# One reduce piece moved behind a later bank in a DLRM tower kernel

## What was changed

The number of pieces behind VectorE's four banks goes from 2, 2, 0, 0 to 1, 2, 1, 0. The pieces keep their order, and nothing else is changed.

```diff
 PIECES = 4
 PIECE = S // PIECES
-PIECES_AFTER = (2, 2, 0, 0)
+PIECES_AFTER = (1, 2, 1, 0)
```

## The computation

```python
e = jnp.stack([tbl_0[ids[:, 0]], ..., tbl_38[ids[:, 38]]], axis=1)   # 512 x 39 x 16
x0 = xk = e
for idx, s in enumerate([128, 128, 128]):
    w = weights[idx].reshape(39, fk, s)
    xk = jnp.einsum('bid,bjd,ijs->bsd', x0, xk, w) + biases[idx][None, :, None]
    outs.append(xk)
z = jnp.sum(jnp.concatenate(outs[1:], axis=1), axis=-1)               # 512 x 256
h = jnp.concatenate([z, dense_ctx], axis=1)
h = jnp.maximum(h @ W_top1 + b_top1, 0.0)
h = jnp.maximum(h @ W_top2 + b_top2, 0.0)
y = h @ W_top3
```

## Where the time went without the edit

| | before |
|---|---|
| time, median of 3 | 700.32 us |
| the profiled execution: time, span | 701.3 us, 699.5 us |
| TensorE matmuls busy | 658.2 us (94%) |
| TensorE weight loads busy | 475.6 us (68%) |
| VectorE busy | 552.5 us (79%) |
| of it, tensor_reduce (256 of them) | 239.7 us |
| ScalarE busy | 493.9 us (71%) |
| GpSimd busy | 293.3 us (42%) |
| chain that ended last: TensorE, VectorE, issue | 62%, 24%, 8% |

### Its profile

One profiled execution on the slowest core, in us unless ns is written; L12 is line 12 of the kernel. 1 busy time (PEld: TensorE's weight loads), 2 busy tenths in 40 slices (PEclk: granted clock), 3 DMA queues, 4 the chain that ended last, 5 costly groups with the idle time before them and its releaser, 6 DMA issues.

```text
span 699.5 us, 11519 instructions
## 1 busy us (share of the span) xinstructions
PE 658.2 (94%) x2746; PEld 475.6 (68%) x2746; DVE 552.5 (79%) x1335; ACT 493.9 (71%) x1597; POOL 293.3 (42%) x274
## 2 busy tenths in 40 slices
PE   0689999999999999999999999999999999999998
PEld 0257676776777677677777677676777777777547
DVE  2368989898966989898965989898975989899800
ACT  2147878787855878787855978787865878689621
POOL 6778887637280553627180462728140400000000
PEclk9999999999999999999999999999999999999879
DMA  6576504040400304040310404040310400000000
GB/s 208 130 223 202 165 4 125 5 122 6 119 8 8 118 4 123 4 122 6 93 33 3 123 4 122 5 122 5 82 40 0 123 0 1 1 1 0 1 0 1
DMA packets 56958, 43.06 MB, mean 62 GB/s; under 512 B 37205, under 2 KB 40138, under 8 KB 56773
## 3 DMA queue, kind: packets, MB, share of 16 engines
q1 hardware_dynamic: 51781, 41.21, 19.7%
q0 software_dynamic: 5120, 1.29, 2.3%
HBM read 40.54 MB, written 1.94 MB: 61 GB/s over the span
## 4 chain that ended last, share of the span: by engine, by line
PE 62%; DVE 24%; issue 8%; DMA 2%; POOL 1%; SPq 1%; DVEq 1%; ACT 0%
PE x_ps L394 13%; PE bank L422 12%; PE bank L424 12%; PE bank L423 12%; DVE x L706 11%; DVE chain L727 10%; PE g_ps L445 5%; PE g_ps L435 4%; POOL emb L340 1%; DVE terms L727 1%; PE bank L465 1%; PE bank L464 1%; PE bank L469 1%; PE turn_ps L379 1%; DVE chain L725 1%
## 5 line engine op out<-in xcount | busy, mean ns | idle before, releaser
L574 ACT ACTIVATE terms<-bank,x_tokens 128x128 f32<-128x128 f32 x1472 | 451.8, 509 | 126.2 <-PE bank L424 117.1
L422 PE MATMUL bank<-w_high,x_high 128*128 128x512 f32 (+1 forms) x640 | 297.6, 465 | 13.8 <-DVE chain L727 10.3
L424 PE MATMUL bank<-w_high,x_low 128*128 128x512 f32 (+1 forms) x640 | 248.7, 389 | 0.0
L423 PE MATMUL bank<-w_low,x_high 128*128 128x512 f32 (+1 forms) x640 | 248.4, 388 | 0.0
L727 DVE SCALAR_TENSOR_TENSOR chain<-bank,x_tokens,chain 128x128 f32<-128x128 f32 x768 | 218.6, 346 | 32.5 <-PE bank L424 32.1
L706 DVE TENSOR_REDUCE x<-terms 128x32 f32<-128x800 f32 x256 | 239.7, 980 | 0.0
L223 POOL TENSOR_TENSOR pairs<-pairs,firsts 117x512 f32<-117x512 f32 x90 | 115.7, 1298 | 223.2 <-DMA pairs<-x_scratch 221.9
L422 PEld LDWEIGHTS bank<-w_high,x_high 128*128 128x128 f32 x640 | 120.1, 188 | 74.7 <-DVE chain L727 30.9
L423 PEld LDWEIGHTS bank<-w_low,x_high 128*128 128x128 f32 x640 | 120.5, 188 | 38.4 <-issue 17.3
L340 POOL DMA_INDIRECT emb<-in_tables,ids_block x130 | 125.0, 962 | 30.0 <-issue 28.9
L424 PEld LDWEIGHTS bank<-w_high,x_low 128*128 128x128 f32 x640 | 120.0, 188 | 25.8
(11 more groups left out here) (45 smaller groups left out, 187.5 us busy)
## 6 DMA issues: line engine op xcount, KB each, us to landing
pairs<-x_scratch SPq DMA_DIRECT2D x96, 234.0 KB
firsts<-x_scratch SPq DMA_DIRECT2D x16, 234.0 KB
w<-in_w SPq DMA_DIRECT2D x4, 624.0 KB, 9.4
fields_twice<-x_scratch SPq DMA_DIRECT2D x32, 78.0 KB
pairs<-x_scratch SPq DMA_DIRECT2D x32, 78.0 KB
w<-in_w SPq DMA_DIRECT2D x1, 2496.0 KB, 11.0
emb<-in_tables,ids_block POOLq DMA_INDIRECT x130
x_scratch<-emb SPq DMA_DIRECT2D x16, 72.0 KB, 2.3
```

Source lines behind the costliest of these rows:

```text
L422: nc.tensor.matmul(ps, high, w1_high[:, ws], start=True, stop=False)
L423: nc.tensor.matmul(ps, high, w1_low[:, ws], start=False, stop=False)
L424: nc.tensor.matmul(ps, low, w1_high[:, ws], start=False, stop=True).then_inc(s_y, 1)
L574: ins = nc.scalar.activation(terms[t % 2][:, :, ACT_FIELDS.index(i)], bank[k % RING][:, S * r:S * (r + 1)], ACT.Copy, scale=x0_tokens[t // ...
```

## A guess before measuring

TensorE and VectorE were taken to set the pace by turns. Tile 3's delay less tile 0's 0.9 us stall adds about 1.1 us a group, 17 us over 15 to 16 groups: 716 us, range 702 to 724.

## Timing with the edit

The changed kernel is slower by 5.2%, some 36 us where 16 were forecast.

A forecast was written before the change was run, and what follows sets the result against it.

The forecast's parts named there:

- that the sum would wait: Tile 3: VectorE idles about 0.8 us for ScalarE's x_high, so the last piece ends late and TensorE's coordinate sum starts 2.1 us later.
- a case without that wait: Strongest way to end not slower: x_high comes a piece earlier, VectorE doesn't idle, sum late by only 1.2 us; about 701 us.
- what the new order costs a group: Per group of four tiles: tile 3's delay less what tile 0 gives back, growth of about 1.1 us.
- a stall of 0.9 us that tile 0 gives back: Tile 0: TensorE's wait for VectorE, about 0.9 us, goes away because PSUM slots are freed sooner.
- nothing in tiles 1 and 2: Tiles 1 and 2 of a group: the moved piece falls into slack.
- the earlier release: Second bank: one reduce (0.93 us) leaves the place ahead, PSUM slots free sooner, TensorE's waits for VectorE (0.56, about 0.9 us) vanish.

## Review

### Why the prediction was wrong

**The main cause.** Nearly all of the loss comes from one place, tile 3 of each group. There VectorE, between its second and third bank, also takes the next group's x1_low (the rest of the layer 0 sum, for which ScalarE's x1_high must be done). The last reduce piece now ends behind this step and the third bank, and TensorE stands idle 2.3 us for it ahead of the coordinate sum, 15 times; with 9 of them its clock falls to half for some 3.4 us. With the old places of the pieces in tile 3 alone, and the new ones in all other tiles, the kernel took 695.76 us instead of 734.50.

**Right: that the sum would wait, and why.** The prediction said that ScalarE's x1_high doesn't move, so that VectorE would come to x1_low a piece early, idle there, and end the last piece late. The trace shows the idle time (0.58 us, forecast about 0.8) and the sum 1.9 us later in its tile (forecast 2.1). With x1_low put behind the last piece, so that it waits for nothing, the kernel took 704.37 us. The prediction gave 701 us for a case without that wait, but it isn't the same case: there x1_low stays ahead of the piece and the sum is 1.2 us late, while here the sum started 0.6 us later than before (6.8 us into its tile instead of 6.2).

**Right in its sum, in part by luck: what the new order costs a group.** Forecast was 1.1 us: the sum and the next tile's first bank 2.1 us later, less a stall of 0.9 us that tile 0 gives back, and nothing in tiles 1 and 2. Groups inside a block whose clock held took 38.5 us after against 37.4 before, so the total came out. Its terms did not: tile 3 grew by 1.36 us (from 8.40 to 9.76), tile 0 shrank by 0.37 (from 9.14 to 8.77), and tiles 1 and 2 together grew by 0.16 (from 19.85 to 20.01). Before the change VectorE had come to the next tile's first bank without idle time, so part of the 1.9 us stayed hidden; and tile 0 gave back less than half of its stall.

**Wrong: the forecast had no term for TensorE's clock.** The prediction priced the idle time as a delay and took every matmul behind it at full speed. In 9 of the 15 places TensorE ran some 3.4 us at half clock, which makes such a group about 1.5 us longer again. With 14 throwaway matmuls in the idle time, which let the sum start no earlier, the clock held at all 15 places and the kernel took 716.16 us, and its loop was 13.0 us shorter than that of the changed kernel. That is the step that failed: 17 us were forecast, the loop lost 32.5, and 13.0 of them are the clock. The Trainium skill, "TensorE: Matmul & The Clock Gate", section "Terms", puts the penalty at half the time spent at half clock; for 3.4 us that is an estimate of 1.7 us, and the groups here agree roughly, with about 1.5. That the 716.16 us fall on the forecast of 716 is luck: near its end this run lacked a dip of the clock that the profiles of the kernels before and after show, which is worth 5.7 us.

**Too small: the last group.** The delay itself, without the clock, cost 19.6 us in the loop, not 17. In the last group no layer 0 is left to hide behind, and the late piece delays the sum in every tile: the tile from 667.33 to 675.70 us took 8.37 us where the same tile before, from 635.13 to 642.84 us, took 7.71. The prediction counted no such term; it is worth some 2 us.

**Right, but not worth what it seemed: the earlier release.** TensorE's waits at the bank for VectorE did go away. Taken alone, with 1, 3, 0 and 0 pieces behind VectorE's four banks, that gains 12 us, 688.58 against 700.59, and tile 0 gives back its 0.9 us in full (about 8.25 us instead of 9.14). In the change most of it is spent: TensorE arrives sooner at a sum that isn't ready, and the longer idle times came with more dips of the clock (9, against 3 where two pieces stay behind the first bank and one stands behind the third, with idle times of 1.6 to 1.9 us).

**Open.** Why the clock held after 6 of 15 stalls of the same length isn't shown by any row.

### What to carry to other kernels

Work that looks movable on an engine with slack has two deadlines: when its buffers must be free, and when somebody needs its result; check the second one against the step in the loop that has another engine's input to wait for. Where a new wait of TensorE of some 2 us appears in each round, the matmuls behind it at half clock can be a term of their own in the forecast; here they cost 13.0 us beside the 19.6 of the delay. Freeing a slot earlier pays only if what TensorE comes to next is ready too.

### What the runs showed of the hardware

Idle times of 2.3 us of TensorE, once in some 40 us, were enough for its granted clock to fall to half for about 3.4 us, and they were so in 9 of 15 cases. Two places in the trace of the changed kernel, each behind such an idle time and with nearly the same transfers, differ in the clock (clock, then DMA share, are the two values ahead of the last):

```profile
117.50:121.50 4.00, 4.00 (x12) 3.07 (x11) 2.63 (x7) 1.72 (x5) 3.86 (x4) 0.57 0.50 166
157.50:161.50 4.00, 4.00 (x20) 3.29 (x19) 3.47 (x12) 2.52 (x8) 3.30 (x4) 1.00 0.54 177
```

In the same 4 us TensorE did 12 matmuls in the one and 20 in the other. Idle times of 1.6 to 1.9 us, with two pieces behind the first bank and one behind the third, came with a dip in 3 of 15 cases. Idle times of 0.9 to 1.2 us, with x1_low put behind the last piece, came with none in the loop of the one execution that was profiled. Matmuls whose result nobody uses held the clock at 1.00 and gave back 13 us, though the sum started no earlier in its tile.
